# Another sequence of the same instructions on every engine of a delta-rule attention and feed-forward kernel

## The edit

Only the order of helpers inside the engines' steps, the place of some `read` guards and one bank change. Number, shape and kind of all instructions stay.

- SyncE: `load_beta` goes from ahead of `load_fb` and `load_w(0)` to behind them.
- The product z3 goes from bank 3 to bank 1, and with it three guards are exchanged: z_product(3) is guarded by lvl_e5, level(6) by t_cp2, turn(3) by z_cp3.
- TensorE: `first_inverse` goes ahead of `level(1)` and `turn(4)`.
- ScalarE: `take_turn(3)` ahead of `take_level6`; `take_zm(6)` ahead of `gate_tanh`; `decays` ahead of `key_norms`; `take_turn(2)` ahead of `take_level5`.
- GpSimd: `softplus_sum` directly behind `softplus_low`, both ahead of `grow_keys(2)`; `head_scalars` behind `grow_keys(2)`.
- VectorE: `round_keys(4)` ahead of `round_qk(4)`.

```diff
-            BK = {... "z3": 3, ...}
+            BK = {... "z3": 1, ...}
...
@@ SyncE
-                        if on(i + 3):
-                            load_beta(i + 3)
                         if on(i + 4):
                             load_fb(i + 4)
                         if on(i + 3):
                             load_w(0, i + 3)
+                        if on(i + 3):
+                            load_beta(i + 3)
...
@@ TensorE
-                        read(eng, "t_cp2", i + 1)
+                        read(eng, "lvl_e5", i + 1)
                         if on(i + 1):
                             z_product(3, i + 1)
...
+                        read(eng, "t_cp2", i + 1)
+                        if on(i + 1):
+                            level(6, i + 1, 1 - par)
                         read(eng, "z_cp3", i + 1)
-                        if on(i + 1):
-                            level(6, i + 1, 1 - par)
-                        read(eng, "lvl_e5", i + 1)
                         if on(i + 1):
                             turn(3, i + 1, 1 - par)
...
+                        read(eng, "diag_cp", i + 2)
+                        if on(i + 2):
+                            first_inverse(i + 2)
                         read(eng, "tap2_k", i + 3)
                         if on(i + 2):
                             level(1, i + 2, par)
                         read(eng, "inv_m4", i + 1)
                         if on(i + 1):
                             turn(4, i + 1, 1 - par)
-                        read(eng, "diag_cp", i + 2)
-                        if on(i + 2):
-                            first_inverse(i + 2)
...
@@ ScalarE
                         if on(i + 1):
+                            take_turn(3, i + 1)
+                        if on(i + 1):
                             take_level6(i + 1, 1 - par)
-                        if on(i + 1):
-                            take_turn(3, i + 1)
...
                         if on(i + 2):
+                            take_turn(2, i + 2)
+                        if on(i + 2):
                             take_level5(i + 2, par)
-                        if on(i + 2):
-                            take_turn(2, i + 2)
...
@@ GpSimd
                         if on(i + 2):
                             grow_keys(1, i + 2)
+                        if on(i + 3):
+                            softplus_low(i + 3)
+                        if on(i + 3):
+                            softplus_sum(i + 3)
+                        if on(i + 2):
+                            grow_keys(2, i + 2)
                         if on(i + 4):
                             head_scalars(i + 4, par)
-                        if on(i + 3):
-                            softplus_low(i + 3)
-                        if on(i + 2):
-                            grow_keys(2, i + 2)
-                        if on(i + 3):
-                            softplus_sum(i + 3)
```

More of the change, by code:

```diff
@@ L346, in adaln_kernel @@
             QUART = P // 4
-            BK = {"proj_k": 5, "proj_q": 0, "proj_v": 0, "proj_z": 5, "gate": 2, "kss": 2, "zss": 3, "diag": 4, "lvl0": 3, "lvl1": 5, "lvl2": 3, "lvl3": 4, "lvl4": 4, "lvl5": 1, "lvl6": 3, "inv_tr": 4, "z1": 5, "y1": 3, "t1": 1, "z2": 0, "y2": 1, "t2": 3, "z3": 3, "y3": 2, "t3": 1, "z4": 2, "y4": 1, "t4": 1, "z5": 1, "y5": 4, "t5": 4, "z6": 4, "y6": 0, "R0": 2, "R1": 0, "W0": 3, "W1": 3, "S0": 3, "S1": 0, "O": 2, "kb_tr": 2}
+            BK = {"proj_k": 5, "proj_q": 0, "proj_v": 0, "proj_z": 5, "gate": 2, "kss": 2, "zss": 3, "diag": 4, "lvl0": 3, "lvl1": 5, "lvl2": 3, "lvl3": 4, "lvl4": 4, "lvl5": 1, "lvl6": 3, "inv_tr": 4, "z1": 5, "y1": 3, "t1": 1, "z2": 0, "y2": 1, "t2": 3, "z3": 1, "y3": 2, "t3": 1, "z4": 2, "y4": 1, "t4": 1, "z5": 1, "y5": 4, "t5": 4, "z6": 4, "y6": 0, "R0": 2, "R1": 0, "W0": 3, "W1": 3, "S0": 3, "S1": 0, "O": 2, "kb_tr": 2}
             def chains(i):
@@ L721, in step @@
                             state(1, i)
-                        read(eng, "z_cp3", i + 1)
+                        read(eng, "t_cp2", i + 1)
                         if on(i + 1):
                             level(6, i + 1, 1 - par)
-                        read(eng, "lvl_e5", i + 1)
+                        read(eng, "z_cp3", i + 1)
                         if on(i + 1):
@@ L1022, in step @@
                         if on(i + 1):
+                            take_zm(6, i + 1)
+                        if on(i + 1):
                             gate_tanh(i + 1)
-                        if on(i + 1):
-                            take_zm(6, i + 1)
                         if on(i + 2):
@@ L1037, in step @@
                         if on(i + 3):
+                            decays(i + 3)
+                        if on(i + 3):
                             key_norms(i + 3)
-                        if on(i + 3):
-                            decays(i + 3)
                         if on(i + 1):
@@ L1427, in step @@
                         if on(i + 2):
+                            round_keys(4, i + 2)
+                        if on(i + 2):
                             round_qk(4, i + 2, par)
-                        if on(i + 2):
-                            round_keys(4, i + 2)
                         if on(i + 3):
```

## The computation

```
h = _rmsnorm(x, norm1_w)
q, k, v = silu(short_conv(h @ w_, conv_)) for wq, wk, wv     # 256 -> 32 heads x 128, 4 taps
g = -exp(A_log) * softplus(h @ f_a @ f_b + dt_bias)          # decay of every key channel
beta = sigmoid(h @ b_w)
q, k = l2norm(q) * scale, l2norm(k)
per token:  St = St * exp(g)
            St = St + beta * k (v - k St)
            o  = q St
og = o * sigmoid(h @ g_a @ g_b);  o = rmsnorm(og) * onorm_w
x = x + o @ wo
```

## Baseline

| | |
|---|---|
| median of 3 runs | 10980.36 us (10976.84 to 10985.16) |
| the profiled execution | 10982.68 us |
| its span, first to last instruction | 10980.9 us |
| mean granted TensorE clock | 0.975 |
| busy, share of the span | TensorE 92%, VectorE 80%, ScalarE 53%, GpSimd 38% |
| the loop (gate_out of the first to the last tile) | 389 to 9968 us |

### Its profile

The page is one execution under the profiler, slowest core; times in us unless marked ns, Lnnn a source line. Parts: engine busy times, 40 slices in busy tenths (PEclk is TensorE's granted clock), DMA queues, the critical chain, the costliest instruction groups (busy, mean ns, idle before and its releaser), DMA issues. The chain is left out here.

```text
span 10980.9 us, 274194 instructions
## 1 busy us (share of the span) xinstructions
PE 10144.1 (92%) x89648; PEld 7268.0 (66%) x89648; DVE 8773.9 (80%) x16670; ACT 5870.0 (53%) x12191; POOL 4217.7 (38%) x6737
## 2 busy tenths in 40 slices
PE   4899999999999999999999999999999999997888
PEld 1577767777677777776777777777777777774333
DVE  2788888888888888888888888888888888884111
ACT  1555555555555555555555555555555555553121
POOL 0344444444444444444444444444444444441000
PEclk7999999999999999999999999999999999998989
DMA  1111111111111111111111111111111111111000
GB/s 36 39 31 31 33 30 31 32 32 30 32 32 31 34 30 31 33 32 30 32 32 31 34 30 31 34 31 30 33 32 30 32 32 31 34 31 37 8 8 11
DMA packets 512026, 332.24 MB, mean 30 GB/s; under 512 B 63056, under 2 KB 509904, under 8 KB 511968
## 3 DMA queue, kind: packets, MB, share of 16 engines
q1 hardware_dynamic: 510912, 327.66, 11.4%
q0 software_dynamic: 1088, 4.26, 0.1%
HBM read 289.28 MB, written 42.47 MB: 30 GB/s over the span
## 5 line engine op out<-in xcount | busy, mean ns | idle before, releaser
L1124 POOL TENSOR_TENSOR KB<-KB,tot 128x256 f32<-128x256 f32 x1547 | 1271.5, 822 | 2912.5 <-PE bank L588 2910.7
L553 PE MATMUL bank<-hn,w_qkv 128*128 (+1 forms) x3108 | 1576.3, 631 | 403.2 <-DMA w_qkv<-in_L_attn_wq_dram 395.8
L1200 DVE SCALAR_TENSOR_TENSOR acc<-bank,hp,acc 128x510 f32<-128x510 f32 (+2 forms) x2331 | 1736.5, 745 | 92.2 <-ACT hnew L857 20.8
L588 PE MATMUL bank<-QKF,KB 128*128 128x128 f32 x12376 | 1728.8, 282 | 36.5 <-DVE QKF L1279 31.7
L588 PEld LDWEIGHTS bank<-QKF,KB 128*128 128x128 f32 x12376 | 1525.6, 191 | 248.4 <-issue 185.6
L1261 DVE COPY_PREDICATED BIG<-masks,bank 128x512 f32<-128x512 int32 x1290 | 1228.5, 952 | 123.0 <-DVE BIG L1244 72.9
L1273 DVE TENSOR_TENSOR QKF<-QKF,tot 128x512 f32<-128x512 f32 x1547 | 1165.2, 753 | 121.8 <-PE bank L588 82.4
L632 PEld LDWEIGHTS bank<-invT,Zm 64*64 64x64 f32 x20592 | 704.3, 135 | 827.4 <-issue 796.4
L1279 DVE TENSOR_SCALAR QKF<-QKF 128x512 f32<-128x512 f32 x1804 | 1180.0, 666 | 8.8
L553 PEld LDWEIGHTS bank<-hn,w_qkv 128*128 128x128 f32 x3108 | 537.0, 192 | 869.3 <-issue 830.3
L856 ACT ACTIVATE acc<-bank,hp 128x512 f32<-128x512 f32 x777 | 533.9, 687 | 885.2 <-PE bank L553 864.2
(11 more groups left out here) (202 smaller groups left out, 19504.7 us busy)
## 6 DMA issues: line engine op xcount, KB each, us to landing
bb<-beta_rows SPq DMA_DIRECT2D x518, 128.0 KB, 3.9
states<-StC SPq DMA_DIRECT2D x288, 128.0 KB, 2.4
w_qkv<-in_L_attn_wk_dram SPq DMA_DIRECT2D x260, 128.0 KB, 2.2
w_qkv<-in_L_attn_wv_dram SPq DMA_DIRECT2D x260, 128.0 KB, 2.1
w_qkv<-in_L_attn_wq_dram SPq DMA_DIRECT2D x259, 128.0 KB, 3.8
StA<-states SPq DMA_DIRECT2D x258, 128.0 KB, 2.1
w_o<-in_L_attn_wo_dram SPq DMA_DIRECT2D x256, 128.0 KB, 2.2
w_fb<-in_L_attn_f_b_dram SPq DMA_DIRECT2D x260, 64.0 KB, 4.0
```

The lines of the kernel that those rows point to most:

```text
L553: mm = eng.matmul(rows(BK["proj_" + "qkv"[n_]]), w_qkv[:, n_, k, :], hn_v[:, k, :, cols], start=(k == 0), stop=(k == KD - 1))
L588: mm = eng.matmul(ps[:, :, ch, :, :], kb[:, ch, :], QKF[par][:, :, ch, :].rearrange("p f (n two m) -> p f n two m", two=2, m=m)[:, :, :, 1 ...
L1124: eng.tensor_tensor(e_, e_, t_.to_broadcast([P, C, P // (2 * m), m]), ALU.mult).then_inc(ev[f"kb_mul{s}"], 1)
L1200: eng.scalar_tensor_tensor(dst, rows(bk)[:, :, 0:BLK - sh], hp[par][:, w_:w_ + 1], dst, ALU.mult, ALU.add).then_inc(ev[("tap_" if t_ < 2 e ...
```

## On the chip

New time over old: 0.9895, so faster.

| | before | changed |
|---|---|---|
| median of 4 runs | 10978.6 us (10976.18 to 10985.16) | 10864.61 us (10852.54 to 10886.61) |
| ratio | | 0.9895, 95% interval 0.9877 to 0.9912 |
| profiled execution, span | 10980.9 us | 10853.0 us |
| mean granted TensorE clock | 0.975 | 0.973 |

The changed kernel is 114 us faster where 128 were forecast; the two profiled executions lie 128 us apart. The spread of its runs has grown from 9 to 34 us, which will turn out to be part of the story.

The account below looks back on a forecast made before the run. Bound: VectorE from gate_out to round_qk 2, then TensorE. From the profiled 10982.7 us, less 197 (VectorE) and 32 (regained), plus 101 (softplus_sum), gives 10854.7, or 10852 against the median; range 10740 to 10925 us.

Parts of the forecast that it names:

- What sets the period: VectorE from gate_out to round_qk 2, then TensorE from level 3; sign: products start 0.15 us after round_qk 2, no slack.
- won step: Step where round_qk 1 goes first and L1290 stands behind softplus_low; put at 36.3 us.
- The landing of wq: On SyncE, wq issued 1.08 us earlier, landing after 2.2 us, before TensorE asks; even a late landing costs nothing.
- What VectorE gives back, 197 us: VectorE's wait for TensorE at L1311 goes: 0.77 us in each of 256 steps, 197 us gained.
- softplus_sum, 101 us lost: On GpSimd, softplus_sum directly behind softplus_low makes L1290 stand behind it: 1.07 us in 94 steps, 101 us lost.
- lost step: Step where round_qk 1 stands behind softplus_low on VectorE; 94 assumed, put at 37.4 us.
- the 32 regained: VectorE's wait at L1261 in lost steps is covered: 94 x 0.34 us, 32 us regained.
- The other edits, nothing: Bank, guard and order edits on TensorE, ScalarE and VectorE: no gain; up to 26 us either way kept for the range.
- Rival 1: softplus_sum never meets L1290 on VectorE, or all steps are won: 10770 us; chance 0.22.
- Rival 2: TensorE becomes the only bound and takes all of its wait for wq: 10553 us; chance 0.05.
- Rival 3: The race of round_qk 1 against softplus_low tips: slower from 84% lost steps, up to 11026 us; chance 0.07.
- Rival 4: wq lands no earlier because another wait holds its issue on SyncE: 11050 us; chance 0.04.

Follow-up runs that it names:

- e4: Changed kernel with half of q's projection product (wq) left out on TensorE, ahead of level 3: 10830.26 us.
- e5: Changed kernel with half of the output product left out on TensorE, behind the products of level 3: 10690.17 us.
- e9: Kernel before, wq still late, with only round_w moved behind start_inverse_t (L1290) on VectorE: 10940.17 us.
- e6: Changed kernel with round_w moved behind start_inverse_t (L1290) on VectorE: 10465.86 us.
- e1: Kernel before with only the beta loads moved behind wq on SyncE: 10733.88 us.
- e2: Changed kernel with GpSimd's order put back to that of before: 10708.42 us.
- e3: Kernel before with only the GpSimd edit: 11054.39 us, 87 us slower than before.
- e10: Changed kernel with round_w moved one place on VectorE, behind round_keys 1 and just ahead of round_qk 1: 10701.9 us.
- e7: Changed kernel with only add_query_squares (L1138) moved on GpSimd to behind grow_keys 6 of the next step: 10490.82 us.
- e8: Changed kernel with round_w behind start_inverse_t on VectorE and add_query_squares behind the next step's grow_keys 6 on GpSimd: 10365.38 us.

## Afterwards

### Why the prediction was right

**What sets the period.** The step named VectorE up to round_qk 2 and the 0.15 us at the earlier trace rows as its sign. For the changed kernel e4 (nothing) and e5 (0.58) bear it out. The won step was put at 36.3 us and takes 36.21. Of the kernel before it is half of the truth: by e9 TensorE with a late wq needs 36.88 us by itself, where the won step takes 36.92. The forecast didn't see how near the two lay; it got the gain right because the early wq takes TensorE's bound well below VectorE's (35.2 us or less by e6). The 35.5 us named as the sign of a wrong chain do appear, in 29 passed steps, but there VectorE's path is shorter by the 1.07 us of L1290, so they don't speak against the chain.

**The landing of wq.** 2.2 us and no wait: confirmed. That even a late landing would cost nothing wasn't tried.

**What VectorE gives back, 197 us.** The wait at L1311 is gone from steps at full clock. A won step gained 0.71 us, 176 in 248 steps, and the low clock of before, gone with the wait, another 33: 209. The forecast's 0.77 a step was a mean that had taken both together. e1 and e2 gained 234 and 259 us against the 210 that the same working gives for them; what they have more goes with the passed steps, 0.7 us each, which the forecast didn't have (60 x 0.7 = 42 in e2).

**softplus_sum, 101 us lost.** Mechanism, price and count were right: 1.07 us at L1290 in a lost step, 37.3 us where 37.4 was said, e3's 0.76 against 0.73, and 96 lost steps where 94 were assumed. In 248 steps this is 77 us with the 32 regained taken off, where the forecast had 69. Two of the signs came out otherwise: TensorE's open waits in a lost step are 1.77 us, not 0.2 to 0.8, and L1290's mean is 1621 ns, not above 1700, because of the passed steps. Two terms were put at nothing. The clock fell in 37 lost steps, at 38.5 instead of 37.3 us: 37 x 1.25 = 46 us lost. The forecast had asked whether the low clock of before stays or goes, with 30 us in the range; it went where it was and came back behind the new waits. And 29 passed steps gave 29 x 0.7 = 20 us.

**The sum.** 209 - 77 - 46 + 20 = 106 us, against 111 by which the 248 steps of the two profiles differ. The other 17 us between the profiled executions lie at the start of the loop, where blocks are opened, and outside the loop, for which the forecast had no term of its own. That the profiles differ by just the 128 us of the forecast is therefore luck in part: parts that it didn't have cancel. The medians differ by 114.

**The other edits, nothing.** e1 and e2 have the same steps, so this holds for all of them together.

**Rival 1** (no collision, 10770) is refuted by the lost steps' rows, and its kernel without that edit exists: e2, at 10708. **Rival 2** (10553) by e4. **Rival 3** needed 84% lost steps; 39% were lost. Its worry was justified all the same: in e4's and e5's profiles, where only TensorE's work differs, 13% and 51% are. **Rival 4** by the landing of 2.2 us. The sentence of the Trainium skill (SBUF — State Buffer, "Who interferes with whom") on an exclusive lock by issue order is borne out in its price. On the order the runs differ in part: L1290 passed a softplus_low whose printed start was 0.17 us earlier in 23 of 248 steps of e10, and one 0.37 us earlier in 29 of the changed kernel; the measurement decides.

### What to carry to other kernels

A wait on the busiest engine is worth only what the next chain leaves of it: look at where the second engine first waits for the first, and that wait is about the gain (0.63 us at L1311 in a won step of before, 0.71 gained). VectorE and GpSimd cost each other whole instructions where both work in SBUF (1.07 us here); put GpSimd's long ones where VectorE reads PSUM (none in e6), and pull two starts that race apart (0.16 us in e10). After an edit of order, look at each moved helper by itself: here the beta loads gave 234 us alone, and GpSimd's order took back 145 of the 259 that the other edits gave together.

### What the runs showed of the hardware

A GpSimd instruction that waits can be passed twice by VectorE, although its printed start is ahead of both (softplus_low 2.19 us instead of 1.27). The share of such steps, of 248, was 3 before, 29 in the changed kernel, 60 and 69 in e2 and e1, 105 in e7, and 23 in e10; what decides it stays open.

TensorE's clock fell to half behind a wait of 1.31 us: in 37 of the 96 lost steps of the changed kernel, in 12 of them before the second wait, of 0.46 us, began, and in 11 of the 42 lost steps of e2, which have no second wait. In no won step of the changed kernel, with waits of 0.22 and 0.46 us, did it fall. Behind the waits for wq of before, 1.46 us by the median in won steps, it fell in 15 steps, the shortest of these waits being 1.82 us, and not behind 27 others at least as long; why it falls behind a shorter wait at L588 stays open. In e6, e8 and e10, which have no lost steps and no late wq, no step that doesn't open a block has it.

TensorE can stand still without printed idle time. In the changed kernel wq's product starts 0.16 us ahead of the printed end of the matmuls in front of it, and where a group of matmuls is released by VectorE it starts 0.15 us behind VectorE's end, with or without printed idle time.
